# First expert stage of a four-layer vision tower: biases in a transfer of their own, second-layer weights asked for behind their products, rows stored by SyncE

## The chip, the cores and the metric

The kernel runs on one core of a Trainium2 chip. The metric is the device time of one execution in microseconds. TensorE does the matrix products, ScalarE the activations, VectorE the elementwise work and reductions, GpSimd smaller elementwise work and its own DMAs (gathers by index among them), and SyncE issues DMAs. In the profile they stand as PE (with PEld for its weight loads), ACT, DVE, POOL and SP; a name with q is an engine's instruction queue.

## What is computed

A batch of 32 images gives 49 patches each, 1568 tokens of width 192, in float32. Four layers of attention and feed-forward follow, with a layer norm behind every part. The change touches the feed-forward part of the first layer, a mixture of 32 experts of which each token takes two:

```python
scores = softmax(xt @ gate_w.T)
topk_w, topk_idx = top_k(scores, 2)              # weights then scaled to sum 1
h = gelu(einsum('nd,edh->enh', xt, W1) + b1)     # 192 -> 512
h = gelu(einsum('enh,ehg->eng', h, W2) + b2)     # 512 -> 512
z = einsum('eng,egb->enb', h, W3) + b3           # 512 -> 64
out_all = einsum('enb,ebo->eno', z, Wl) + bl     # 64 -> 192
y = (out_all of the two chosen experts * topk_w).sum(axis=1)
```

## The kernel before

The program has six stages, each ended by a barrier of all engines (`stage.__exit__`: the block's end at L324, the clearing of its semaphores at L326, a second barrier at L327). The second, `deep_experts`, is the one that changes. At its start `routing` sorts the tokens' choices by expert into tiles of 128 slots; each tile belongs to one expert, and for these inputs 38 tiles are worked on. `exp_of` holds the expert of each tile, `row_of` the token of each slot. `last` is one less than the number of tile pairs; the loops run over pairs, with u as the tile's parity, and nearly all buffers are double, indexed by u.

Per tile t the stage does the following, each step on the engine named:

- GpSimd gathers the 128 rows of `h_rows` into `xin` (`next_rows`, L928 to L933: wait for `x_ps`, copy one column of `row_of` to `row_next`, then an indirect DMA), four tiles ahead.
- TensorE transposes the rows (`turn`, L940 to L942, counted by `x_ps`), ScalarE copies them to `xT` (L1095).
- First layer on TensorE with `wA` (L948, L953, `h1_ps`); gelu with bias on ScalarE in four blocks into `hid` (`first_act`, L1102, `h1_made`).
- Second layer with `wB` (L1048, 16 products in float32, `h2_ps`); gelu with bias into `hid2` (`second_act`, L1108, `h2_made`).
- Third layer with `wC` (L1059, `z_ps`), ScalarE's copy (L1113) and VectorE's sum (L1146, `z_made`).
- Last layer with `wC` (L1066, `y_ps`); VectorE copies the result to `yo` (L1143, the very last one L1150, `y_made`), and it is stored to `slots_out` (`store_y`, L1159 to L1161).

TensorE's order in the loop (L1071 to L1078) is written out by hand: second layer of t, last layer of t - 1, first layer of t + 1, third layer of t, turn of t + 2. The weights of each tile come by three DMAs that SyncE issues, since they depend on the tile's expert: `load_a` (L995, 384 KB), `load_b` (L998, 1028 KB, the second layer's weights with the two bias vectors as 8 more columns of each row) and `load_c` (L1001, 224.5 KB). Each reads the expert's number with `value_load` first. SyncE works strictly in order:

```python
for u in range(2):
    t = i * 2 + u
    hold(sp, y_ps, t + 1)
    load_c(t + 1, 1 - u)
    hold(sp, h2_made, t + 1)
    load_b(t + 2, u)
    hold(sp, h1_ps, t + 2)
    load_a(t + 3, 1 - u)
```

`hold` waits for a semaphore and adds an instruction that does nothing, so that what follows is behind the wait. GpSimd's loop (L1164 to L1170) is `next_rows(t + 4)`, `store_y(t)`, a wait for the landing of that store, and a count on `y_left`, by which VectorE knows that a `yo` buffer is free. GpSimd also waits, ahead of its first gather, until `slots_out` has been cleared by SyncE's seven transfers (`cleared`). The later `middle_experts` stage has the same build in smaller form, with `store_y` on SyncE (L1217) and only gathers on GpSimd.

Of the kernel before, what the change touches and what calls it, by code (L numbers as in the profile page):

```python
# [47 lines left out]
SLOT = 128  # L48
# [109 lines left out]
def build(nc, d, out):  # L158
    top = ExitStack()
    with top:  # L160
        def sb(name, shape, dt=F32):
            return top.enter_context(nc.sbuf_tensor(name, shape, dt))
# [106 lines left out]
        wA = [sb(f"wA{u}", [128, FF + FF // 2]) for u in range(2)]  # L269
        wB = [sb(f"wB{u}", [128, 2056]) for u in range(2)]  # L270
        wC = [sb(f"wC{u}", [128, 4 * 64 + D + 1]) for u in range(2)]
# [686 lines left out]
        def deep_experts():  # L958
# [4 lines left out]
            with stage() as ctx:  # L963
                sem = lambda n: ctx.semaphore(f"e0_{n}")
                two = lambda n: [sem(n + "0"), sem(n + "1")]
                x_in, wa_in, wb_in, wc_in, y_out = map(two, "x_in wa_in wb_in wc_in y_out".split())
                x_ps, xT_made, h1_ps, h1_made, h2_ps, h2_made, z_ps, zhi_made, z_made, y_ps, y_made, y_left = map(
                    sem, "x_ps xT_made h1_ps h1_made h2_ps h2_made z_ps zhi_made z_made y_ps y_made y_left".split())
                softmax_scalar, place_tensor, _, place_pool, choose_vector, _, tables_made, listed = routing(0, sem)
# [12 lines left out]
                def _(sp):  # L982
# [19 lines left out]

                    load_a(0, 0)
                    load_b(0, 0)
                    load_c(0, 0)
                    load_a(1, 1)
                    load_b(1, 1)
                    hold(sp, h1_ps, 1)
                    load_a(2, 0)
                    with sp.Fori(0, last) as i:  # L1010
                        for u in range(2):
                            t = i * 2 + u
                            hold(sp, y_ps, t + 1)
                            load_c(t + 1, 1 - u)
                            hold(sp, h2_made, t + 1)
                            load_b(t + 2, u)
                            hold(sp, h1_ps, t + 2)
                            load_a(t + 3, 1 - u)
                    hold(sp, y_ps, last * 2 + 1)
                    load_c(last * 2 + 1, 1)  # L1020
                    hold(sp, wa_in[0], last * 16 + 32)

                @block.tensor
# [65 lines left out]
                def _(act):  # L1089
# [8 lines left out]
                    def first_act(t, u, nth):  # L1098
                        act.wait_ge(wb_in[u], nth * 16)
                        act.wait_ge(h1_ps, t + 1)  # L1100
                        for m in range(HB):
                            act.activation(hid[u][:, m, :], h1_at(m), ACT.Gelu,  # L1102
                                           bias=wB[u][:, 2048 + m:2049 + m]).then_inc(h1_made, 1)

                    def second_act(t, u):
                        act.wait_ge(h2_ps, t + 1)
                        for m in range(4):
                            ins = act.activation(hid2[u][:, m, :], h2_at(m), ACT.Gelu, bias=wB[u][:, 2052 + m:2053 + m])  # L1108
                        ins.then_inc(h2_made, 1)
# [23 lines left out]
                def _(dve):  # L1133
# [4 lines left out]
                    with dve.Fori(0, last + 1) as i:  # L1138
                        for u in range(2):
                            t = i * 2 + u  # L1140
                            dve.wait_ge(y_left, t + 1)
                            dve.wait_ge(y_ps, t + 1)
# [4 lines left out]
                                                     zhi[:, :], ALU.add, ALU.add).then_inc(z_made, 1)  # L1147
                    dve.wait_ge(y_left, last * 2 + 3)
                    dve.wait_ge(y_ps, last * 2 + 3)
                    dve.tensor_copy(yo[1][:, :], y_at).then_inc(y_made, 1)  # L1150

                @block.gpsimd
                def _(pool):
                    place_pool(pool)
                    last = before_last(pool)
                    pool.sem_inc(y_left, 3)
                    hold(pool, cleared, TMAX * SLOT // (64 * 16) * 16)

                    def store_y(t, u):  # L1159
                        hold(pool, y_made, t + 3)  # L1160
                        pool.dma_start(slots_out[ds(t * SLOT, SLOT), :], yo[u][:, :]).then_inc(y_out[u], 16)  # L1161

                    first_rows(pool)
                    with pool.Fori(0, last) as i:  # L1164
                        for u in range(2):
                            t = i * 2 + u
                            next_rows(pool, t + 4, u)
                            store_y(t, u)
                            hold(pool, y_out[u], i * 16 + 16)
                            pool.sem_inc(y_left, 1)  # L1170
                    for u in range(2):
                        store_y(last * 2 + u, u)
                    for u in range(2):
                        hold(pool, x_in[u], last * 16 + 32)
                        hold(pool, y_out[u], last * 16 + 16)

# [1272 lines left out]
def lay_out(i):  # L2449
# [50 lines left out]
    d["e0_a"] = ek(i["L0_ffn_W1"])  # L2500
    d["e0_b"] = np.concatenate([er(i["L0_ffn_W2"]), col(i["L0_ffn_b1"]), col(i["L0_ffn_b2"])], -1)
    wl = np.concatenate([i["L0_ffn_Wl"], i["L0_ffn_bl"][:, None]], 1)
# [22 lines left out]
```

## Time and profile before

| | |
|---|---|
| time, median of 3 runs | 1205.51 us (1203.58 to 1207.26) |
| the profiled execution's own time | 1212.47 us |
| its span, from the first instruction to the last | 1210.8 us |
| granted TensorE clock, mean over the span | 0.888 |
| TensorE busy | 964.9 us, 80% |
| VectorE, ScalarE, GpSimd busy | 382.4, 409.8, 373.7 us |
| second layer of the stage (L1048) | 1216 records, 145.8 us |
| DMA, whole program | 147.70 MB, mean 122 GB/s |
| `wB<-e_b` in the stage | 38 issues of 1028.0 KB, median 6.5 us to landing |
| `slots_out<-yo` by GpSimd | 38 issues of 96.0 KB, median 4.2 us to landing |

The profile shows one execution. Each row of a timeline has the start and the busy time in microseconds, the engine, the line of the kernel, the operation, what it writes and reads, how often it stands there, and in brackets how long the engine was idle before and what ended that. Landing is the time from a DMA's issue until its semaphore has the full count. "records" of a float32 product are two per `matmul` call.

### The profile page before, as it was taken

The numbers are of one execution on the slowest core, as the hardware profiler recorded it, in microseconds if no ns is written. First come the engines' busy times: TensorE is split into PE (matmuls) and PEld (weight loads), VectorE is DVE, ScalarE is ACT, GpSimd is POOL, SyncE is SP. The second block draws the span as 40 slices with busy tenths as digits, with TensorE's granted clock in tenths as the row PEclk, the third lists the DMA queues.
The fourth block names the chain that finished last, engine by engine and source line by source line (L and its number), as shares of the span: only waits on it lengthen the run. The fifth ranks groups of instructions, "written<-read, shape, count | busy, mean of one in ns | idle before, by whom it ended". The sixth has DMA issues, their size and how long they took to land. (4 is left out here: it accounts for less than half of the span.)

```text
span 1210.8 us, 24426 instructions
## 1 busy us (share of the span) xinstructions
PE 964.9 (80%) x8724; PEld 869.1 (72%) x8724; DVE 382.4 (32%) x955; ACT 409.8 (34%) x1037; POOL 373.7 (31%) x594
## 2 busy tenths in 40 slices
PE   5943999999998079989884986489999998538884
PEld 5942888888987068888773876378888887427774
DVE  3346010111011143544423000225666654441222
ACT  1210344444443034565532232234444432013331
POOL 0113122222222253342102211325555533223554
PEclk9975899999999577999986999679999998658998
DMA  7239588887886510000003785000000000025784
GB/s 223 86 68 241 171 271 269 274 265 259 279 269 201 140 30 20 19 19 15 12 6 121 251 250 186 11 6 6 11 11 11 11 6 6 6 89 174 216 248 125
DMA packets 50491, 147.70 MB, mean 122 GB/s; under 512 B 9802, under 2 KB 25910, under 8 KB 45112
## 3 DMA queue, kind: packets, MB, share of 16 engines
q1 hardware_dynamic: 40344, 129.20, 34.1%
q0 software_dynamic: 8736, 16.80, 4.8%
q10 hardware_dynamic: 1344, 0.78, 0.3%
q8 instruction: 45, 0.74, 0.2%
q14 instruction: 22, 0.18, 0.0%
HBM read 130.55 MB, written 16.20 MB: 121 GB/s over the span
## 5 line engine op out<-in xcount | busy, mean ns | idle before, releaser
L1048 PE MATMUL ps<-hid,wB 128*128 128x128 f32 x1216 | 145.8, 279 | 6.1 <-ACT hid L1102 6.0
L1048 PEld LDWEIGHTS ps<-hid,wB 128*128 128x128 f32 x1216 | 140.7, 194 | 10.7 <-ACT hid L1102 10.3
L948 PE MATMUL ps<-xT,wA 128*128 128x128 f32 x712 | 96.1, 284 | 0.0
L948 PEld LDWEIGHTS ps<-xT,wA 128*128 128x128 f32 x712 | 92.3, 201 | 0.2
L2274 POOL TENSOR_TENSOR big<-big 128x392 f32<-128x392 f32 x48 | 51.4, 1094 | 100.4 <-DVE big L2341 99.9
L1108 ACT ACTIVATE hid<-ps,wB 128x128 f32<-128x128 f32 x152 | 43.4, 369 | 108.4 <-PE ps L1048 108.4
L931 POOL COPY row_next<-row_of 128x1 int32 x50 | 9.2, 183 | 212.1 <-DMA slots_out<-yo 107.5
L918 POOL DMA_INDIRECT xin<-h_rows,row_next x50 | 49.0, 980 | 38.2 <-POOL row_next L931 37.5
L953 PE MATMUL ps<-xT,wA 64*128 64x128 f32 x712 | 60.0, 296 | 0.0
L1102 ACT ACTIVATE hid<-ps,wB 128x128 f32<-128x128 f32 x152 | 43.5, 369 | 40.5 <-DMA wB<-e_b 25.4
L1143 DVE COPY yo<-ps 128x192 f32<-128x192 f32 x38 | 13.6, 357 | 134.6 <-PE ps L1066 134.6
L940 PE MATMUL ps<-t_ident,xin 128*128 128x128 f32 x72 | 23.7, 330 | 37.5 <-DMA xin<-h_rows,row_of 17.1
L953 PEld LDWEIGHTS ps<-xT,wA 64*128 64x128 f32 x712 | 46.1, 190 | 9.0 <-issue 0.7
L1262 PE MATMUL ps<-wB,hid 128*128 128x192 f32 x192 | 39.4, 360 | 13.7 <-ACT hid L1292 13.5
L1146 DVE SCALAR_TENSOR_TENSOR zT<-ps,wC,zhi 64x128 f32<-64x128 f32 x38 | 13.0, 343 | 113.7 <-ACT zhi L1113 113.7
L1262 PEld LDWEIGHTS ps<-wB,hid 128*128 128x128 f32 x192 | 34.4, 208 | 16.5 <-ACT hid L1292 15.9
L1292 ACT ACTIVATE hid<-ps,wB 128x128 f32<-128x128 f32 x96 | 26.6, 376 | 57.8 <-DMA wB<-e_b 55.5
L940 PEld LDWEIGHTS ps<-t_ident,xin 128*128 128x128 f32 x72 | 10.4, 144 | 49.6 <-issue 21.9
L1621 PE MATMUL ps<-hT,t_wqk 96*128 96x196 f32 x192 | 42.5, 382 | 0.6 <-ACT hT L1769 0.6
L2043 PE MATMUL ps<-hT,t_wq 96*128 96x196 f32 x192 | 41.7, 365 | 0.0
L1407 PE MATMUL ps<-wB,hid 128*128 128x192 f32 x216 | 39.9, 335 | 1.1 <-issue 1.1
L1621 PEld LDWEIGHTS ps<-hT,t_wqk 96*128 96x128 f32 x192 | 38.6, 225 | 1.0 <-ACT hT L1769 0.9
(302 smaller groups left out, 2051.5 us busy)
## 6 DMA issues: line engine op xcount, KB each, us to landing
wB<-e_b SPq DMA_DIRECT2D x38, 1028.0 KB, 6.5
wA<-e_a SPq DMA_DIRECT2D x36, 576.0 KB, 4.8
wA<-e_a SPq DMA_DIRECT2D x39, 384.0 KB, 6.4
wB<-e_b SPq DMA_DIRECT2D x16, 675.0 KB, 5.8
wB<-e_b SPq DMA_DIRECT2D x18, 576.0 KB, 5.1
wC<-e_c SPq DMA_DIRECT2D x38, 224.5 KB
slots_out<-common SPq DMA_DIRECT2D x7, 768.0 KB, 13.1
slots_out<-yo POOLq DMA_DIRECT2D x38, 96.0 KB, 4.2
```

What stands on the lines that cost most here:

```text
L918: pool.indirect_dma_start(xin[u][:, :], None, h_rows, bass.IndirectOffsetOnAxis(index, 0)).then_inc(x_in[u], 16)
L940: pe.transpose(ps[:, bank, 0:SLOT], x[:, 0:128], ident[:, :])
L948: pe.matmul(out_of(m), w[:, m * 128:(m + 1) * 128], x[:, 0, :], start=(m < 2), stop=False, skip_group_check=True)
L953: mm = pe.matmul(out_of(m), w[p:p + 64, o:o + 128], x[p:p + 64, 1, :], start=False, stop=True, skip_group_check=True)
L1048: mm = pe.matmul(h2_at(m), w2[:, k, m * 128:(m + 1) * 128], hid[u][:, k, :], start=(k == 0 and m == 0), stop=(k == 3), skip_group_check=True)
L1102: act.activation(hid[u][:, m, :], h1_at(m), ACT.Gelu, bias=wB[u][:, 2048 + m:2049 + m]).then_inc(h1_made, 1)
L1108: ins = act.activation(hid2[u][:, m, :], h2_at(m), ACT.Gelu, bias=wB[u][:, 2052 + m:2053 + m])
L1262: mm = pe.matmul(y_at(u), hid[u][:, k, :], w2[:, k, :], start=(k == 0), stop=(k == FM - 1))
L1407: mm = pe.matmul(y_at(u), hid[u][:, k, :], w2[:, k, :], start=(k == 0), stop=(k == FM - 1))
L1621: mm = pe.matmul(part(bank, n % 2, 128, CW), w[:, k, n * 128:(n + 1) * 128], x[:, k, :], start=(k == 0), stop=(k == 1))
L2043: mm = pe.matmul(part(bank, ab, 128, CW), w[:, k, h * 256 + ab * 128:h * 256 + (ab + 1) * 128], hT[u % 2][:, k, :], start=(k == 0), stop=( ...
L2274: ins = pool.tensor_tensor(x, x, y, ALU.add)
```

## The change

The eight bias columns leave `wB` for buffers of their own (`bias12`), loaded by a new small DMA `load_d` (128 rows of 32 bytes) with semaphores `wd_in`. ScalarE's first activation waits for `wd_in` in place of `wb_in`. In SyncE's loop the load of b waits for the second layer's products (`h2_ps`) in place of ScalarE's activations (`h2_made`), and the order of the loop becomes b, d, a, c, store. The rows are stored by SyncE in place of GpSimd; GpSimd's loop only gathers. VectorE waits for the landing of the stores itself (`y_out`), and the wait for the cleared `slots_out` moves to SyncE. `y_left` goes.

```diff
-        wB = [sb(f"wB{u}", [128, 2056]) for u in range(2)]
+        wB = [sb(f"wB{u}", [128, 2048]) for u in range(2)]
+        bias12 = [sb(f"bias12_{u}", [128, 8]) for u in range(2)]
...
-                    load_a(0, 0)
-                    load_b(0, 0)
-                    load_c(0, 0)
-                    load_a(1, 1)
-                    load_b(1, 1)
+                    def load_d(t, u):
+                        sp.dma_start(bias12[u][:, :], piece("e0_d", t)).then_inc(wd_in[u], 16)
+
+                    def store_y(t, u):
+                        hold(sp, y_made, t + 3)
+                        sp.dma_start(slots_out[ds(t * SLOT, SLOT), :], yo[u][:, :]).then_inc(y_out[u], 16)
+
+                    for u in range(2):
+                        sp.sem_inc(y_out[u], 16 + 16 * u)
+                    for u in range(2):
+                        load_a(u, u)
+                        load_d(u, u)
+                        load_b(u, u)
+                        if u == 0:
+                            load_c(0, 0)
+                    hold(sp, cleared, TMAX * SLOT // (64 * 16) * 16)
                     hold(sp, h1_ps, 1)
                     load_a(2, 0)
+                    hold(sp, y_ps, 1)
+                    load_c(1, 1)
                     with sp.Fori(0, last) as i:
                         for u in range(2):
                             t = i * 2 + u
-                            hold(sp, y_ps, t + 1)
-                            load_c(t + 1, 1 - u)
+                            hold(sp, h2_ps, t + 1)
+                            load_b(t + 2, u)
                             hold(sp, h2_made, t + 1)
-                            load_b(t + 2, u)
+                            load_d(t + 2, u)
                             hold(sp, h1_ps, t + 2)
                             load_a(t + 3, 1 - u)
-                    hold(sp, y_ps, last * 2 + 1)
-                    load_c(last * 2 + 1, 1)
+                            hold(sp, y_ps, t + 2)
+                            load_c(t + 2, u)
+                            store_y(t, u)
+                    for u in range(2):
+                        store_y(last * 2 + u, u)
                     hold(sp, wa_in[0], last * 16 + 32)
+                    for u in range(2):
+                        hold(sp, y_out[u], last * 16 + 32 + 16 * u)
...
-                        act.wait_ge(wb_in[u], nth * 16)
+                        act.wait_ge(wd_in[u], nth * 16)
                         act.wait_ge(h1_ps, t + 1)
                         for m in range(HB):
                             act.activation(hid[u][:, m, :], h1_at(m), ACT.Gelu,
-                                           bias=wB[u][:, 2048 + m:2049 + m]).then_inc(h1_made, 1)
+                                           bias=bias12[u][:, m:m + 1]).then_inc(h1_made, 1)
...
-                            dve.wait_ge(y_left, t + 1)
+                            dve.wait_ge(y_out[1 - u], i * 16 + 16)
...
-                    pool.sem_inc(y_left, 3)
-                    hold(pool, cleared, TMAX * SLOT // (64 * 16) * 16)
-
-                    def store_y(t, u):
-                        hold(pool, y_made, t + 3)
-                        pool.dma_start(slots_out[ds(t * SLOT, SLOT), :], yo[u][:, :]).then_inc(y_out[u], 16)
-
                     first_rows(pool)
                     with pool.Fori(0, last) as i:
                         for u in range(2):
-                            t = i * 2 + u
-                            next_rows(pool, t + 4, u)
-                            store_y(t, u)
-                            hold(pool, y_out[u], i * 16 + 16)
-                            pool.sem_inc(y_left, 1)
-                    for u in range(2):
-                        store_y(last * 2 + u, u)
+                            next_rows(pool, i * 2 + u + 4, u)
                     for u in range(2):
                         hold(pool, x_in[u], last * 16 + 32)
-                        hold(pool, y_out[u], last * 16 + 16)
```

## Rows read from the trace of the kernel before

**Rows 1.** The page, busy times and slices: busy us, share, instructions; tenths busy.
```profile
PE 964.9 (80%) x8724; PEld 869.1 (72%) x8724; DVE 382.4 (32%) x955; ACT 409.8 (34%) x1037; POOL 373.7 (31%) x594
...
DMA  7239588887886510000003785000000000025784
```
**Rows 2.** Stretches of time: busy by engine (PE, PEld, DVE, ACT, POOL), clock, DMA.
```profile
135.00:260.00 125.00, 120.79 (x1109) 110.72 (x1109) 12.61 (x36) 53.79 (x184) 31.43 (x54) 1.00 0.84 271
260.00:380.00 120.00, 114.00 (x1051) 104.84 (x1050) 12.25 (x35) 50.50 (x172) 29.37 (x51) 1.00 0.81 267
```
**Rows 3.** Timeline: last-layer products, four of 39.
```profile
132.32 0.49 PE L1066 MATMUL ps<-wC,zT 65*128 65x192 f32 x2
...
262.69 0.33 PE L1066 MATMUL ps<-wC,zT 65*128 65x192 f32 x1
...
374.87 0.49 PE L1066 MATMUL ps<-wC,zT 65*128 65x192 f32 x2
...
381.38 0.49 PE L1066 MATMUL ps<-wC,zT 65*128 65x192 f32 x2
```
**Rows 4.** Waits from 135 to 260 us: total us, times, longest.
```profile
POOL row_next L931 <- DMA slots_out<-yo: 65.8, 17, 6.1
...
ACT hid L1102 <- DMA wB<-e_b: 19.4, 12, 2.3
```
**Rows 5.** Waits from 260 to 380 us.
```profile
ACT hid L1102 <- DMA wB<-e_b: 5.9, 5, 1.6
PE ps L940 <- DMA xin<-h_rows,row_next: 5.8, 9, 1.1
```
**Rows 6.** Timeline of two slots, from 200 to 215 us.
```profile
200.38 0.49 PE L1066 MATMUL ps<-wC,zT 65*128 65x192 f32 x2
...
201.73 0.34 SPq L1001 DMA_DIRECT2D wC<-e_c  x1
...
202.98 0.33 SPq L998 DMA_DIRECT2D wB<-e_b  x1
...
204.22 0.33 SPq L995 DMA_DIRECT2D wA<-e_a  x1
...
210.34 1.14 ACT L1102 ACTIVATE hid<-ps,wB 128x128 f32<-128x128 f32 x4 [1.34 <-DMA wB<-e_b]
...
210.76 3.65 PEld L1048 LDWEIGHTS ps<-hid,wB 128*128 128x128 f32 x32 [0.28 <-ACT hid L1102]
...
214.44 0.49 PE L1066 MATMUL ps<-wC,zT 65*128 65x192 f32 x2
```
**Rows 7.** Line L998 (load of b), issues from 135 to 260 us.
```profile
DMA to landing us min/median/max: 5.4/7.0/7.7
```
**Rows 8.** Line L998 (load of b), issues from 260 to 380 us.
```profile
DMA to landing us min/median/max: 5.0/5.8/7.3
```
**Rows 9.** Line L995 (load of a), issues from 135 to 260 us.
```profile
DMA to landing us min/median/max: 5.4/6.6/7.8
```
**Rows 10.** Timeline of the stage's end.
```profile
391.24 0.36 DVE L1150 COPY yo<-ps 128x192 f32<-128x192 f32 x1 [0.78 <-POOLq L132]
...
403.12 1.02 POOL L1848 DMA_INDIRECT found<-slots_out,slot_of  x1 [9.60 <-POOLq L327]
```
**Rows 11.** Line L324 from 385 to 410 us: min/median/max ns, first and last start.
```profile
L324 POOLq DRAIN  x1: 6434/6434/6434, 394.9 to 394.9; - x1
```
**Rows 12.** Line L324 from 740 to 770 us, the middle stage's end.
```profile
L324 POOLq DRAIN  x1: 1527/1527/1527, 741.4 to 741.4; - x1
```
**Rows 13.** Timeline of the middle stage's end.
```profile
752.77 0.36 DVE L1316 TENSOR_TENSOR yo<-ps,wB 128x192 f32<-128x192 f32 x1 [6.22 <-PE ps L1262]
...
756.73 0.96 POOL L2258 DMA_INDIRECT found<-slots_out,slot_of  x1 [19.48 <-POOLq L327]
```
**Rows 14.** Timeline of SyncE in the middle stage: a store and the next load.
```profile
689.63 0.36 SPq L1217 DMA_DIRECT2D slots_out<-yo  x1
690.82 0.33 SPq L1213 DMA_DIRECT2D wB<-e_b  x1
```

More of the change, by code:

```diff
@@ L965, in deep_experts @@
                 two = lambda n: [sem(n + "0"), sem(n + "1")]
-                x_in, wa_in, wb_in, wc_in, y_out = map(two, "x_in wa_in wb_in wc_in y_out".split())
-                x_ps, xT_made, h1_ps, h1_made, h2_ps, h2_made, z_ps, zhi_made, z_made, y_ps, y_made, y_left = map(
-                    sem, "x_ps xT_made h1_ps h1_made h2_ps h2_made z_ps zhi_made z_made y_ps y_made y_left".split())
+                x_in, wa_in, wb_in, wc_in, wd_in, y_out = map(two, "x_in wa_in wb_in wc_in wd_in y_out".split())
+                x_ps, xT_made, h1_ps, h1_made, h2_ps, h2_made, z_ps, zhi_made, z_made, y_ps, y_made = map(
+                    sem, "x_ps xT_made h1_ps h1_made h2_ps h2_made z_ps zhi_made z_made y_ps y_made".split())
                 softmax_scalar, place_tensor, _, place_pool, choose_vector, _, tables_made, listed = routing(0, sem)
@@ L1107, in second_act @@
                         for m in range(4):
-                            ins = act.activation(hid2[u][:, m, :], h2_at(m), ACT.Gelu, bias=wB[u][:, 2052 + m:2053 + m])
+                            ins = act.activation(hid2[u][:, m, :], h2_at(m), ACT.Gelu, bias=bias12[u][:, 4 + m:5 + m])
                         ins.then_inc(h2_made, 1)
@@ L1147, in _ @@
                                                      zhi[:, :], ALU.add, ALU.add).then_inc(z_made, 1)
-                    dve.wait_ge(y_left, last * 2 + 3)
+                    dve.wait_ge(y_out[1], last * 16 + 32)
                     dve.wait_ge(y_ps, last * 2 + 3)
@@ L2500, in lay_out @@
     d["e0_a"] = ek(i["L0_ffn_W1"])
-    d["e0_b"] = np.concatenate([er(i["L0_ffn_W2"]), col(i["L0_ffn_b1"]), col(i["L0_ffn_b2"])], -1)
+    d["e0_b"] = er(i["L0_ffn_W2"])
+    d["e0_d"] = np.concatenate([col(i["L0_ffn_b1"]), col(i["L0_ffn_b2"])], -1)
     wl = np.concatenate([i["L0_ffn_Wl"], i["L0_ffn_bl"][:, None]], 1)
```

## The prediction

> **What bounds the kernel now.** I read the page first: TensorE is busy for 80% of the span, and in the DMA row of the slices (30.3 us each) the longest stretch at 7 and 8 is slices 6 to 12, from 151 to 363 us [rows 1]. That stretch is the first expert stage, the only place that the change touches. The table by stretches of time gives what is left there: between 135 and 380 us TensorE works 234.8 of 245 us at full clock, and the DMA engines are 81 to 84% busy [rows 2]. So two resources are near their limit, and the question is which wait sets the length of a slot (one tile of 128 rows, 38 of them).
>
> I measure slots from one last-layer product to the next, and count from its start, L. From L = 132.32 to 381.38 there are 36 slots in 249.06 us: 6.92 us each, and with the short last one 37 of 6.90. The shortest ordinary ones, as 374.87 to 381.38 (6.51), show the floor of TensorE, 6.5 us [rows 3]. The excess over the floor is 37 x 0.40 = 14.8 us.
>
> The waits tell two kinds of slot apart. Up to 260 us ScalarE waits for the wB transfer 12 times (19.4 us), and TensorE in turn for ScalarE. After 260 us the wB waits shrink to 5.9 us, but TensorE waits 5.8 us for gathered rows (xin) [rows 4, 5]. The second kind has its cause on GpSimd, which gathers and stores: ahead of its gathers it stood 65.8 us in the first part alone waiting for stores to land [rows 4].
>
> A late slot followed step by step [rows 6]: L = 200.38; SyncE issues c at 201.73, b at 202.98 (L + 2.60), a at 204.22. b's data let ScalarE start at 210.34, 7.36 later; TensorE's second layer starts 0.42 behind it, and the last-layer product 3.68 after that, at 214.44. The ring closes over two slots: 2.60 + 7.36 + 0.42 + 3.68 = 14.06 us, 7.03 a slot. It binds when b takes more than 6.3 us to land. The median of b's landing is 7.0 us before 260 us and 5.8 us after [rows 7, 8]; with 2.5 for the average issue the ring gives 6.8 for the first part (measured 6.86: 19 slots from 132.32 to 262.69 [rows 3]) and less than the floor for the second, where the rows were late instead.
>
> The stage's end is the third piece. The last copy to yo starts at 391.24, and GpSimd's first work of the next stage stands at 403.12 [rows 10]. In between GpSimd's queue is in a drain of 6.43 us, begun at 394.9, and the barrier of all engines can come only behind it [rows 11].
>
> **Part 1: stores leave GpSimd.** GpSimd loses 38 stores (0.58 us each) and the waits for their landing; it keeps 40 gathers. A gather is then asked for as soon as the turn of its slot is done, some 4 us behind L, and its rows are used two slots later, so some 9 us are there for it. The 5.8 us of TensorE waits for rows go.
>
> The drain shortens. GpSimd's drain takes 6.43 us after 78 DMAs of its own (40 gathers, 38 stores), and at the end of the middle stage, where it has 18 gathers behind it, 1.53 us [rows 11, 12]: 82 and 85 ns per DMA. That makes 3.3 us for 40, and it now starts when the last gather has landed, near 383 us (the last one needs only the turn of the tile before last), so it is over before the last copy. What is late next is the last store itself: in the middle stage, where SyncE stores, the last copy starts at 752.77 and GpSimd's next work at 756.73, 3.96 us later [rows 13]. Here the same way takes 403.12 − 391.24 = 11.88 us [rows 10]. That is 7.9 us of gain; the other engines resume 0.8 us before GpSimd here and may not gain that part, so 7.1 to 7.9, and I take 7.3. If the drain had a fixed part that stays on the path, the gain would be 0; the proportion above speaks against it.
>
> **Part 2: stores join SyncE's order.** SyncE's loop is now b, d, a, c, store; so ahead of b(t+2) stand c(t+1) and the store, not c alone. Naming the wait for the second layer's products (h2_ps) ahead of b instead of ScalarE's (h2_made) gains nothing: SyncE reaches that line after c, which waits for the later last-layer product, and by the time b goes, at 202.98, both conditions are true: b follows c by SyncE's own step of 1.25 us and a follows b by 1.24 [rows 6]. A store reads no expert number; its step behind c is an estimate, c's issue of 0.34 and about 0.15 for the wait and the address, as the copy is done by then. In the middle stage a load follows a store by 690.82 − 689.63 = 1.19 us [rows 14]. So c at L + 1.35, store at L + 1.85, b at L + 3.05. b is asked for 0.45 us later than now, d at L + 4.3, a at L + 5.5 (now L + 3.84), done at 5.9; the next c's condition falls due at L + 7.0, so SyncE itself has 1.1 us to spare. Cost bounds for the store in this place: 0.3 us (its issue alone) to 1.2 us (a whole step), I take 0.45 net.
>
> a(t+3) is used at the first layer two slots on, L + 13.3. Landing takes 5.4 to 7.8 us [rows 9], so at worst L + 13.3: no cost for most, 0.1 us at the edge. VectorE's copy now waits for the store of two slots before: issued at L + 1.85 and landed some 7 us later like its neighbours in the queue, needed at L + 13.6; nothing is queued behind it. The wait for the cleared rows moves from GpSimd to SyncE ahead of a(2), which goes at 125.6, when clearing is long over. Two more issues at the stage's start delay b(0) from 105 to about 107.5 us for a use at 126.6. All three cost nothing.
>
> **Part 3: biases apart.** ScalarE's first activation waits for d (128 rows of 32 bytes), TensorE for b itself. d is 1.24 us behind b in the same queue. That the queue serves in order shows in a's landing: 384 KB, issued 1.24 behind b, takes 6.6 us where b's 1028 KB take 7.0 [rows 7, 9]. So d lands with or behind b; I add 0.15 us (0 to 1.2). The gain that the change could bring here, TensorE no longer held the 0.42 us of ScalarE's first block, would need d to land first.
>
> The Trainium skill (DMA: Bandwidth & Descriptors, Queues, rings and completion order) says that a completion increment lands only after every earlier write of the same DMA engine. By that rule d can't pass b, and the trace's landings of a agree; if it did not hold here, the 0.42 would come off the ring.
>
> **Sum for a slot.** Twice the slot = 3.0 (b's average issue) + landing + 0.15 + 0.42 + 3.68. For the landing I take 5.9 to 6.3: the gather now travels in the later part of b's time, as in the second part of the stage (5.8), and the store no longer mixes in from a queue of its own, but goes in order before b. That gives 6.58 to 6.78, and as late and early slots don't average out against a floor of 6.5, I take **6.70**. The saving is 37 x 0.20 = 7.4 us. Against the profiled execution: 1212.5 − 7.3 − 7.4 = 1197.8; that one ran 7.0 us over the median of the three runs, so **1190.8 us**.
>
> **Rivals.**
> - Full floor: d lands early enough, or b in 5.5 us, and every slot takes 6.5 us: 14.8 + 7.3 = 22.1 us, 1183.4. For it: TensorE alone needs no more. Against: the DMA engines would have to be 88% busy (0.83 x 6.90 / 6.5). 0.15.
> - Only the end gains: b's later request takes back what the rows' waits give, slot 6.9: 1198.2. 0.17.
> - The drain stays (a fixed cost of GpSimd's DMA use), slots as forecast: 1198.1. 0.13.
> - Slower: the b request is the one mechanism. SyncE asks for b behind c and the store, and ScalarE's start hangs on d behind b. With the first part's landing of 7.0 everywhere and d 0.5 late, twice the slot is 3.0 + 7.0 + 0.5 + 4.1 = 14.6, 7.3 a slot: +14.8 − 7.3 = +7.5 us, 1213. It costs more than the end gives from a slot of 7.1 us on, that is, when b and d together take over 7.1 us to land. 0.10.
>
> **How the numbers follow.** Forecast 1190.8, chance 0.45 (its own range 1185 to 1196). Low end 1183 from the full floor, high end 1204, into the slower rival (slot 7.05), since the two middle rivals at 1198 lie inside. About 0.3% (3.6 us) is what a measurement can tell from no change: faster, below 1201.9, takes the forecast, the floor and nearly all of the two at 1198: 0.85. Within: 0.08. Slower: 0.07.
>
> **What would show it.** Right: GpSimd's last drain short and before the barrier, next stage within 4 us of the last copy; no TensorE wait on xin after the first tiles; SyncE's order c, store, b with b near L + 3.05; ScalarE's first activation waiting for bias12. Wrong: slots of 7 us with waits on bias12 or wB (the slower rival), b issued later than L + 3.5, the wait for d well behind b, or a GpSimd drain of 6 us still on the path.

## The result

| | before | after |
|---|---|---|
| median of 20 executions each, same chip | 1205.29 us (1200.35 to 1217.68) | 1199.44 us (1190.55 to 1210.55) |
| ratio | | 0.9944, 95% interval 0.9917 to 0.997 |
| the profiled execution's own time | 1212.47 us | 1192.93 us |

The change gives about 6.7 us (0.0056 x 1205). The ratio is taken over the fast executions of each kernel alone, the medians over all, which is why the medians differ by a little less, 5.85 us. The forecast was 1190.8, a gain of 14.7: right in direction, but more than double what came. The time is inside the range, near the one that the rival "only the end gains" gave (1198.2).

The two profiled executions differ by 19.5 us, but only 6.15 of that arise in this stage: L begins at 132.32 before and 132.36 after, and the next stage's first gather stands at 403.12 and 396.97. The rest lies behind this stage, where the code is the same, and executions of one kernel spread by as much. So I compare this stage by its slots and its end, and the whole kernel by the ratio.

### The profile page after: what moved, and what is told of

It is laid out like the page before. It is cut to its first block and busy times, and to the rows that moved or that the text cites. A ratio compares the mean times of both kernels' runs of the same rounds, so it can differ in the third digit from the quotient of the medians.

```text
span 1191.1 us, 24596 instructions
## 1 busy us (share of the span) xinstructions
PE 955.6 (80%) x8724; PEld 858.5 (72%) x8724; DVE 382.8 (32%) x955; ACT 409.3 (34%) x1037; POOL 350.9 (29%) x556
## 5 line engine op out<-in xcount | busy, mean ns | idle before, releaser
L1127 ACT ACTIVATE hid<-ps,bias 128x128 f32<-128x128 f32 x152 | 43.4, 369 | 98.9 <-PE ps L1067 98.9
L1121 ACT ACTIVATE hid<-ps,bias 128x128 f32<-128x128 f32 x152 | 43.5, 369 | 52.4 <-DMA bias<-e_d 46.3
L1297 ACT ACTIVATE hid<-ps,wB 128x128 f32<-128x128 f32 x96 | 26.6, 375 | 56.7 <-DMA wB<-e_b 53.5
L1853 POOL DMA_INDIRECT found<-slots_out,slot_of x32 | 31.9, 997 | 27.6 <-POOLq L328 16.6
```

Of the source, the lines that this page charges most:

```text
L1121: act.activation(hid[u][:, m, :], h1_at(m), ACT.Gelu, bias=bias12[u][:, m:m + 1]).then_inc(h1_made, 1)
L1853: pool.indirect_dma_start(found[u % 2][:, k, j, :], None, slots_out, bass.IndirectOffsetOnAxis(slot_of[:, k, u * CT + j:u * CT + j + 1], 0 ...
```

## The profile after

The end of the stage, from the timeline and from the rows of the block's end (line L325: ns min/median/max, first and last start):

```profile
392.92 0.36 DVE L1169 COPY yo<-ps 128x192 f32<-128x192 f32 x1 [0.69 <-PE ps L1085]
...
396.97 0.96 POOL L1853 DMA_INDIRECT found<-slots_out,slot_of  x1 [16.61 <-POOLq L328]
```
```profile
L325 POOLq DRAIN  x1: 3331/3331/3331, 385.4 to 385.4; - x1
...
L325 SPq DRAIN  x1: 7/7/7, 395.2 to 395.2; - x1
```

GpSimd's drain is 3.33 us, begun 7.5 us ahead of the last copy, and the barrier waits for SyncE. The last copy is followed by the next stage 4.05 us later, where it was 11.88 [rows 10]. This part gained 7.8 us.

The slots gained nothing. L, the start of a last-layer product, runs from 132.36 to 389.26, 37 slots of 6.94 us (before, from 132.32 to 387.60, 6.90):

```profile
132.36 0.49 PE L1085 MATMUL ps<-wC,zT 65*128 65x192 f32 x2
...
389.26 0.49 PE L1085 MATMUL ps<-wC,zT 65*128 65x192 f32 x2
```

The stretches of time say the same against [rows 2]: TensorE no busier, the DMA engines at 84 and 85% where they were at 84 and 81.

```profile
135.00:260.00 125.00, 119.96 (x1103) 110.11 (x1104) 12.61 (x36) 53.53 (x183) 20.82 (x36) 1.00 0.84 270
260.00:380.00 120.00, 114.72 (x1046) 104.21 (x1045) 11.91 (x34) 50.43 (x172) 20.47 (x36) 1.00 0.85 268
```

The waits from 135 to 380 us (us in total, times, longest), against [rows 4, 5]:

```profile
POOL row_next L932 <- PE ps L943: 187.4, 36, 11.6
...
ACT hid L1121 <- DMA bias<-e_d: 45.1, 28, 2.6
...
PE ps L1067 <- ACT hid L1121: 10.1, 17, 1.3
```

GpSimd waits only for the turn, and no row has TensorE waiting for gathered rows. But ScalarE's wait for a transfer has grown from 19.4 + 5.9 to 45.1 us, now for the small one, and TensorE waits behind it. Two slots of the timeline show where SyncE is:

```profile
200.33 0.49 PE L1085 MATMUL ps<-wC,zT 65*128 65x192 f32 x2
...
201.60 0.33 SPq L1002 DMA_DIRECT2D wC<-e_c  x1
202.23 0.35 SPq L1009 DMA_DIRECT2D slots_out<-yo  x1
...
204.08 0.34 SPq L999 DMA_DIRECT2D wB<-e_b  x1
205.24 0.33 SPq L1005 DMA_DIRECT2D bias<-e_d  x1
206.48 0.33 SPq L996 DMA_DIRECT2D wA<-e_a  x1
...
207.56 0.49 PE L1085 MATMUL ps<-wC,zT 65*128 65x192 f32 x2
...
208.84 0.33 SPq L1002 DMA_DIRECT2D wC<-e_c  x1
209.42 0.36 SPq L1009 DMA_DIRECT2D slots_out<-yo  x1
210.59 0.33 SPq L999 DMA_DIRECT2D wB<-e_b  x1
210.85 1.14 ACT L1121 ACTIVATE hid<-ps,bias 128x128 f32<-128x128 f32 x4 [1.95 <-DMA bias<-e_d]
```

In the second slot b is asked at L + 3.03, as forecast. In the first it is L + 3.75: between the store and b lies the turn of SyncE's loop, 0.7 us, once in two slots. In the kernel before the same turn lies between a and c, where SyncE waits for TensorE anyway. From b's request to ScalarE's start it takes 6.31 us on the mean (31 slots; before 6.88), so ScalarE starts 9.70 us behind L, and the ring is 9.70 + 0.42 + 3.68 = 13.80, 6.90 a slot. The landings of b and of d, all slots:

```profile
DMA to landing us min/median/max: 4.8/5.1/7.2
```
```profile
DMA to landing us min/median/max: 4.1/4.5/6.5
```

d, 4 KB, takes 4.5 us, nearly as long as the 1024 KB of b ahead of it, and it is what ScalarE waits for. It is asked 1.16 us behind b, so by the medians it lands 0.56 us behind b (1.16 + 4.5 − 5.1).

## The experiments

The table has all kernels whose whole time compares, each timed beside the kernel before; each slot is that of one profile. Of the edits only the lines that tell are shown, and the table gives the whole order of a slot. The requests of b are medians behind L, in the first and second slot of the loop's pair (the stores are GpSimd's in "before" and "only biases apart"). "ScalarE" is the start of the activation that uses this b or its biases, behind the same L, mean of 31 slots; where ScalarE's wait for a transfer sets the slots, the ring gives (ScalarE + 4.10) / 2 as the slot, 4.10 being the 0.42 and 3.68 us behind it. "End" is the time from the last copy to the next stage. "Gain" is worked out from one profile: 37 x (6.90 − slot) + 11.88 − end.

| kernel | SyncE's order | b asked at | ScalarE | slot | end | gain | ratio, 95% |
|---|---|---|---|---|---|---|---|
| before | c, b, a, turn | 2.60 / 2.43 | 9.40 | 6.90 | 11.88 | | |
| after | c, store, turn, b, d, a | 3.75 / 3.03 | 9.70 | 6.94 | 4.05 | 6.2 | 0.9944 (0.9917 to 0.997) |
| the same again | | 3.76 / 3.03 | 9.68 | 6.91 | 4.04 | 7.3 | 0.9929 (0.9894 to 0.9963) |
| turn moved | c, store, b, d, a, turn | 3.20 / 3.27 | 10.02 | 7.06 | 4.02 | 1.8 | 0.998 (0.9948 to 1.0012) |
| the same again | | 3.20 / 3.27 | 9.98 | 7.11 | 4.01 | 0.1 | 1.0 (0.9965 to 1.0034) |
| biases back | c, store, turn, b, a | 3.49 / 3.04 | 9.75 | 6.93 | 4.03 | 6.7 | 0.9941 (0.991 to 0.9973) |
| only biases apart | c, b, d, a, turn | 2.60 / 2.43 | 9.05 | 6.78 | 11.75 | 4.5 | 0.9968 (0.9937 to 0.9999) |
| b first | b, c, d, store, a, turn | 1.05 / 0.96 | 9.02 | 6.67 | 4.02 | 16.2 | 0.9841 (0.9794 to 0.9888) |
| store last | c, b, d, a, store, turn | 2.62 / 2.43 | 9.05 | 6.63 | 4.01 | 17.8 | 0.9825 (0.9772 to 0.9878) |
| pause ahead of b | c, pause, b, d, a, store, turn | 3.31 / 3.07 | 9.42 | 6.85 | 4.02 | 9.8 | 0.9899 (0.9812 to 0.9985) |
| pause behind b | c, b, pause, d, a, store, turn | 2.79 / 2.48 | 8.98 | 6.63 | 4.02 | 17.8 | 0.9851 (0.9765 to 0.9937) |
| store last, biases back | c, b, a, store, turn | 2.61 / 2.45 | 9.45 | 6.75 | 4.00 | 13.5 | 0.9834 (0.9781 to 0.9886) |
| store last, d first | c, d, b, a, store, turn | 3.83 / 3.62 | 8.63 | 6.53 | 4.02 | 21.4 | 0.9817 (0.978 to 0.9854) |
| after, d first | c, store, turn, d, b, a | 4.62 / 4.12 | 8.97 | 6.84 | 4.04 | 10.2 | 0.9933 (0.9896 to 0.997) |
| drain held back | as after | 3.76 / 3.03 | | 6.94 | 7.38 | 3.0 | 0.9969 (0.9935 to 1.0002) |

A gain of 1 us is 0.0008 of the time. Turned into ratios so, the gains lie inside the intervals of the last column, but for one just outside (store last, biases back: 0.9888, interval to 0.9886, the largest difference from a ratio, 0.0054). So what is measured for the whole kernel is in the main what this stage shows. The two pairs of repeated kernels differ by 0.03 and 0.05 us in their slots; differences of that size say nothing here.

**The loop's turn.** SyncE's loop begins with c and the store, so that the turn lies behind a.

```diff
+                    next_weights(0, 0)
+                    with sp.Fori(0, last - 1) as i:
                         for u in range(2):
+                            finish(i * 2 + u, u)
+                            next_weights(i * 2 + u + 1, 1 - u)
```

> The changed kernel with SyncE's loop cut at another place: its turn lies between a and c, as in the kernel before, no longer between the store and b. Theory A (the request time of b sets the slot; the loop's turn makes b 0.7 us late in every second slot, 3.75 in place of 3.03 us behind L): b at L + 3.05 in both kinds of slot, slots of 6.77 us in place of 6.94, some 6 us less than the changed kernel, ratio to the kernel before 0.989. Theory B (the transfers themselves set the slot, the DMA engines being 85% busy, whatever the time of the request): slots stay at 6.9, ratio 0.994.

The edit did what it says, yet the kernel is slower than the one after the change, not faster. The requests of b are even, but only 0.15 us earlier on the mean, and from b to ScalarE's start it now takes 6.78 us. A second time, to see whether that was one odd execution:

> The kernel with the loop's turn between a and c (order c, store, b, d, a), a second time and unchanged, since its first profile gave a slot of 7.06 us and a ratio of 0.998 against 0.989 expected, while the order c, b, d, a, store with its turn in the same place gave 6.63. The two differ only in where the store stands. If a store ahead of b is what costs (b asked 0.6 to 0.7 us later, and the store's packets in the queues ahead of b's), the slot is again 7.0 to 7.1 and the ratio 0.996 to 1.000. If the first was an outlier, the slot is 6.8 to 6.9 and the ratio 0.990 to 0.993.

It was not: slot 7.11. So the turn delays b in every second slot, but no run shows that this costs anything. In the kernel after the change ScalarE starts 9.66 us behind L in the slots with b at 3.75, and 9.72 in those with b at 3.03 (means of 15 and 16). Why ScalarE starts still later with the turn moved (10.0) stays open; what the profiles show is b's landing, a median of 6.4 us there and 5.1 after the change.

**The biases.** Back into wB, in the order after the change (ScalarE waits for wB, no d; b now waits for ScalarE's reading of the old biases):

```diff
-                            load_b(t + 2, u)
                             hold(sp, h2_made, t + 1)
-                            load_d(t + 2, u)
+                            load_b(t + 2, u)
```

> The changed kernel with the biases back in b's rows: no small transfer, one step less on SyncE, ScalarE waits for wB. Theory A (d lands just behind b and costs little; the request of b is what counts): slots 6.85, ratio 0.992. Rival C (the small transfer, with its wait behind b, is what ate the gain): slots 6.7, ratio 0.987.

No difference from the kernel after the change. And that part alone, on the kernel before:

```diff
                             load_b(t + 2, u)
+                            load_d(t + 2, u)
```

> The kernel before with the biases apart and nothing else: stores stay on GpSimd, b is asked for at L + 2.5 as before, d one step behind it, a one more. Theory A: ScalarE waits for d some 0.1 to 0.3 us longer than for b, slots 6.95 to 7.0, GpSimd's drain stays at 6.4 us on the path: 2 to 4 us more than the kernel before, ratio 1.002 to 1.003. If the split by itself helps, the ratio is below 1.

I expected a loss; the slot is 6.78, 0.12 shorter, and the ratio's interval ends just below 1. TensorE's and GpSimd's waits for rows and stores are still there (waits, 135 to 375 us), so ScalarE was not the only one to set the slot:

```profile
POOL row_next L932 <- DMA slots_out<-yo: 89.9, 22, 6.6
...
ACT hid L1109 <- DMA bias<-e_d: 16.7, 13, 1.9
...
PE ps L941 <- DMA xin<-h_rows,row_next: 3.9, 7, 1.0
```

**No small transfer at all.** The loop leaves out load_d, so most tiles get the biases of others and the output is wrong; only this stage's slots are read.

```diff
-                            hold(sp, h2_made, t + 1)
-                            load_d(t + 2, u)
```

> The changed kernel without the small transfer in the loop: the biases of the first two tiles serve all others, so the output is not the reference's. TensorE waits for b itself, ScalarE for nothing; a and the next requests come 1.15 us earlier. Theory A: ring 3.4 + 5.9 (b alone) + 3.7 (no ScalarE block behind it) = 13.0, slots of 6.6, ratio 0.985. If d cost nothing: 6.9, ratio 0.994.

Slot 6.71, still not the floor: ScalarE no longer waits for a transfer, but TensorE waits for b itself, asked at 3.50 and 3.04 us. The slot is 0.23 shorter than after the change. That is near half of the 0.42 us of ScalarE's first block, which a ring over two slots would gain when TensorE alone waits; with the biases inside b, where there is no d either but ScalarE waits, it was not gained (6.93). This points to ScalarE's wait for what comes with b as the cost, whether the biases travel in b or behind it; b is also asked 0.12 us earlier on the mean, and the two were not separated. The waits, 135 to 380 us:

```profile
PEld ps L1065 <- ACT hid L1119: 8.2, 14, 1.3
...
PE ps L1065 <- DMA wB<-e_b: 3.5, 7, 1.0
```

**SyncE's order.** b as the first of a slot, then the store as the last of a slot:

```diff
+                        hold(sp, h2_ps, t + 1)
+                        load_b(t + 2, u)
+                        hold(sp, y_ps, t + 1)
+                        load_c(t + 1, 1 - u)
```

> The changed kernel with SyncE's loop in the order b, c, d, store, a: b really is asked for right behind the second layer's products, about L + 1.1 in place of 3.4. Theory A: its data are there before they are wanted, slots of 6.5 to 6.6 us, 13 us less than the changed kernel, ratio 0.983. Theory B: slots stay near 6.9, ratio 0.994. Should SyncE's five steps (5 x 1.2 us and a turn of 0.7) become the limit, slots of 6.6 to 6.8.

```diff
+                        load_a(t + 3, 1 - u)
+                        if store:
+                            store_y(t - 1, 1 - u)
```

> The changed kernel with SyncE's loop in the order c, b, d, a, store: only the request of b moves, back to where the kernel before had it (L + 2.5 in place of 3.4 on the mean), the store goes behind a. Theory A (ring over two slots: request of b + time to ScalarE's start + 4.1 us; the change lost its gain by the later request): ring 2.5 + 6.3 + 4.1 = 12.9, slots of 6.6 to 6.7, 9 to 12 us less than the changed kernel, ratio 0.985 to 0.987. Theory B (the DMA engines' work sets when b is ready, 9.7 us behind L, whenever it is asked for): slots 6.9, ratio 0.994.

Both beat both kernels. With the store last, b goes at 2.6 and 2.4 us as in the kernel before, ScalarE starts 6.53 us later, and the ring gives (2.52 + 6.53 + 4.10) / 2 = 6.58. Measured are 37 slots of 6.63, less than the 6.70 forecast for the change: the gain is there once nothing stands between c and b.

```profile
133.20 0.49 PE L1092 MATMUL ps<-wC,zT 65*128 65x192 f32 x2
...
378.55 0.49 PE L1092 MATMUL ps<-wC,zT 65*128 65x192 f32 x2
```

"Only biases apart" has b at the same 2.60 and 2.43 and ScalarE at the same 9.05, but its stores are GpSimd's and its slot is 6.78. So taking the stores off GpSimd is worth 0.15 us a slot, 5.6 us in all, where it delays nothing in SyncE's order.

Asking b 1.5 us earlier still brings no more: ScalarE starts 9.0 us behind L in both. With b first the DMA engines are at 88 and 89%, and c, now behind b, is late (stretches of time, then waits from 135 to 380 us):

```profile
135.00:260.00 125.00, 122.82 (x1144) 114.28 (x1143) 13.30 (x38) 54.35 (x185) 21.79 (x37) 1.00 0.88 280
260.00:375.00 115.00, 112.37 (x1052) 104.29 (x1049) 11.90 (x34) 50.68 (x173) 19.66 (x34) 1.00 0.89 279
```
```profile
ACT hid L1128 <- DMA bias<-e_d: 26.9, 25, 2.0
...
PE ps L1085 <- DMA wC<-e_c: 3.8, 12, 1.0
```

**Store or pause.** "Turn moved" and "store last" differ only in the store's place, and by 0.43 to 0.48 us a slot. A store ahead of b delays the requests of b, d and a, and it puts 96 KB into the queues ahead of b. A pause, an unused reading of the expert's number, does only the first. The edits are against "store last":

```diff
+                        piece("e0_b", t + 2)
                         load_b(t + 2, u)
                         hold(sp, h2_made, t + 1)
```

> The kernel with the order c, b, d, a, store, with a pause in the place where the kernels with long slots have the store: SyncE reads the expert's number once more, unused, ahead of b. No byte moves, but b, d and a are asked some 0.7 us later, at about 3.2, 4.4 and 5.6 us behind the last layer's start, as in the kernel with the order c, store, b, d, a and its turn behind a (slots of 7.06 and 7.11). Theory D (what costs is the store's data in the queues ahead of b's): slot 6.60 to 6.72, b to ScalarE's start down from 6.53 to 5.7 to 6.0, ratio 0.980 to 0.987. Theory R (what costs is the time at which b, d and a are asked): slot 7.0 to 7.1, ScalarE's start near 10.0 behind the last layer's start, ratio 0.996 to 1.001.

and behind b it delays only d and a:

```diff
                         load_b(t + 2, u)
+                        piece("e0_d", t + 2)
                         hold(sp, h2_made, t + 1)
```

> The same with the pause behind b, ahead of d: b is asked at 2.5 us, as with the store last, d and a at about 4.4 and 5.6. It tells whose request counts, if one does. If the time of b counts, or the data of the store ahead of it: slot 6.60 to 6.70, ratio 0.981 to 0.987. If it is the time of the small transfer d or of a: slot 6.9 to 7.1 by the whole 0.7 us on ScalarE's start or half of it, ratio 0.991 to 1.001.

Neither theory of the first has it whole: b is asked 0.6 to 0.7 us later and the slot is 6.85, 0.22 longer. That is one half of the difference; the other 0.21 to 0.26 comes with the store itself. From b's request to ScalarE's start it takes 6.21 us with the pause ahead of b and 6.78 and 6.74 with the store there, at nearly the same time of request (3.19 and 3.24 us on the mean). The second is clear: d at 4.2 to 4.5 and a at 5.4 to 5.8 cost nothing, the slot is 6.63. So it is b's own request that counts, at a little over half its delay on ScalarE's start (9.05 to 9.42), and the store ahead of it. How the store lengthens b's way is not shown; that its 96 KB stand in the queues ahead of b's is the likely reason. ScalarE's waits, pause ahead of b and pause behind it:

```profile
ACT hid L1129 <- DMA bias<-e_d: 32.3, 19, 2.9
```
```profile
ACT hid L1129 <- DMA bias<-e_d: 21.6, 16, 2.4
```

**The biases once more, with the store last** (the edit against "store last").

```diff
-                        load_b(t + 2, u)
                         hold(sp, h2_made, t + 1)
-                        load_d(t + 2, u)
+                        load_b(t + 2, u)
```

> The changed kernel with SyncE's order of a slot c, b, a, store (the store behind everything), and with the biases back in wB: no transfer d, b asked behind the reading of the biases, ScalarE's first layer waits for wB. SyncE steps between the product of the first layer and a are fewer than in the kernel with c, b, d, a, store by one (1.15 us), and b should be asked at 2.4 to 2.6 us after a slot's last layer begins as there. Theory T (in this stage the slot follows what stands ahead of b on SyncE, not where the biases travel): slot 6.62 to 6.70, ratio to before 0.982 to 0.986, as with the biases apart and the store last (6.63, 0.9825). Rival R (b's transfer ends only just before ScalarE needs the biases, and the biases apart are worth what the kernel of before shows for them, 6.90 - 6.78 = 0.12 us a slot): slot 6.75 or more, ratio 0.986 to 0.990.

Undecided: the profile's slot (6.75) is the rival's, the ratio (0.9834) the theory's, and its interval holds both. ScalarE starts at 9.45 with the biases in b and at 9.05 with them apart, and the same two values stand in the table for "before" and "only biases apart"; the step of SyncE that d takes also moves a back, and the two were not separated. With the store ahead of b ("after" and "biases back", 9.70 and 9.75) the difference is gone.

**The small transfer ahead of the big one.** With the store last, against that kernel:

```diff
-                        hold(sp, h2_ps, t + 1)
-                        load_b(t + 2, u)
                         hold(sp, h2_made, t + 1)
                         load_d(t + 2, u)
+                        load_b(t + 2, u)
```

> The kernel with the order c, b, d, a, store and d put ahead of b: c, d, b, a, store. b is asked one step of SyncE later, at about 3.6 to 3.8 us after the last layer begins, later than in the changed kernel (3.39 on the mean), but with no store ahead of it, d at about 2.5 and a as before. It tells what of the changed kernel's slot is the request time of b and what is the store that stands ahead of b. Theory T1 (the slot follows the request of what ScalarE or the second layer waits for last): ScalarE starts early on d, and then the second layer waits for b: landing 5.0 to 5.8 after 3.7 is 8.7 to 9.5, less one slot of 6.9 is 1.8 to 2.6 after the last layer begins plus nothing, which is earlier than the second layer's earliest start (3.6): then the slot is as with the store last or shorter, 6.55 to 6.65, ratio 0.980 to 0.984. Theory T2 (the small transfer lands with the big one whatever the order, since the queue still carries a, c and b of the slot ahead, so that a later b only moves the rest): slot 6.65 to 6.8, ratio 0.984 to 0.989. Theory T3 (request time of b counts whole, as in the forecast's sum, half of 1.2 us): slot 7.2, ratio above 1.0.

Slot 6.53, slightly under the first theory's lower bound; the kernel has the lowest time of all that compute the whole function, 1183.65 us against 1205.83 for the kernel before beside it, though its ratio (0.9817) is not told apart from that with the store last (0.9825). b is asked later than in the kernel after the change (3.72 us against 3.39 on the mean), yet nearly nothing waits: ScalarE's only wait at its first activation is for TensorE, and TensorE is busy for 239.2 of 240 us (waits; stretches of time; landing of b):

```profile
ACT hid L1127 <- PE ps L954: 28.1, 37, 0.8
```
```profile
135.00:260.00 125.00, 124.88 (x1170) 116.77 (x1169) 13.66 (x39) 56.68 (x193) 22.00 (x38) 1.00 0.83 277
260.00:375.00 115.00, 114.37 (x1074) 106.60 (x1073) 12.24 (x35) 51.93 (x177) 19.69 (x34) 1.00 0.86 287
```
```profile
DMA to landing us min/median/max: 4.8/5.0/6.1
```

And the same exchange as the one edit to the kernel after the change:

> The changed kernel with one edit: the small transfer d is asked ahead of b, not behind it (order c, store, d, b, a; the loop's turn still between the store and what follows). Theory Q (ScalarE of the changed kernel waits since d, asked behind b, has its packets behind those of b in the same queues and lands with it; ahead of b it is free of it, as where the order c, d, b, a, store gave 6.53 us a slot and no wait of ScalarE for a transfer): d is then asked where b was, at 3.0 and 3.75 us, and ScalarE has stopped waiting or nearly so; b is asked at 4.2 and 4.9 us, its landing is 4.8 to 5.0, and the second layer wants it 2.9 us behind the next slot's last layer, that is 9.4 us behind this one's at a slot of 6.5, so that in every second slot TensorE waits some 0.3 to 0.5 us for wB. Slot 6.65 to 6.75, ratio to before 0.984 to 0.988, the rows of ScalarE waiting for the biases under 10 us where the changed kernel has 45. Rival S (the store ahead and the loop's turn are what cost, whichever small transfer goes first): slot 6.85 to 6.95, ratio 0.991 to 0.996, and the waits stay.

The mechanism is as theory Q says, the size is not. The first row is d's landing, 1.6 us where it was 4.5 behind b; then TensorE's wait for b from 135 to 380 us, and the timeline from 145 to 162 us, two slots that wait:

```profile
DMA to landing us min/median/max: 1.5/1.6/2.6
```
```profile
PE ps L1066 <- DMA wB<-e_b: 7.0, 7, 2.0
```
```profile
148.65 1.14 ACT L1120 ACTIVATE hid<-ps,bias 128x128 f32<-128x128 f32 x4 [0.73 <-PE ps L954]
...
150.03 3.83 PE L1066 MATMUL ps<-hid,wB 128*128 128x128 f32 x32 [0.36 <-DMA wB<-e_b]
...
153.70 0.49 PE L1084 MATMUL ps<-wC,zT 65*128 65x192 f32 x2
...
155.83 1.14 ACT L1120 ACTIVATE hid<-ps,bias 128x128 f32<-128x128 f32 x4 [0.79 <-PE ps L954]
...
157.62 3.83 PE L1066 MATMUL ps<-hid,wB 128*128 128x128 f32 x32 [0.83 <-DMA wB<-e_b]
```

ScalarE starts as soon as the first layer is done, but the second layer begins 1.38 and 1.79 us behind ScalarE's start, where it is 0.8 to 0.9 in nearly all slots of "store last, d first", which wait for nothing. The b of these two was asked 4.69 and 4.80 us behind its L and has not landed. Of the seven waits in the row, six are for a b asked at 4.6 us or later. Over 32 slots, those that use such a b take 7.10 us on the mean, and those whose b was asked near 4.12 take 6.61. So the changed kernel is caught both ways: d behind b holds ScalarE, and d ahead of b makes b late, because the store and the turn already stand ahead of both. Slot 6.84 instead of the 6.65 to 6.75 expected, and a ratio (0.9933) like that of the changed kernel.

**The drain.** GpSimd waits for the last stores before its block ends, so that its drain starts late, with everything else the same:

```diff
                         hold(pool, x_in[u], last * 16 + 32)
+                        hold(pool, y_out[u], last * 16 + 32 + 16 * u)
```

> The changed kernel in which GpSimd, with its gathers alone, also waits for the last stores to land before it ends its part, so that its drain starts behind them. If the drain's place on the path is what the stage's end had cost: drain of 3.33 us begun near 395, next stage 3.3 us later than in the changed kernel, ratio 0.997. If the drain runs down while GpSimd waits: no difference, ratio 0.994.

```profile
L325 POOLq DRAIN  x1: 3331/3331/3331, 394.4 to 394.4; - x1
```
```profile
392.08 0.36 DVE L1169 COPY yo<-ps 128x192 f32<-128x192 f32 x1 [0.68 <-PE ps L1085]
...
399.46 0.96 POOL L1854 DMA_INDIRECT found<-slots_out,slot_of  x1 [18.54 <-POOLq L328]
```

The same 3.33 us now stand on the path, and the way from last copy to next stage is 7.38 us, 3.3 longer. So the end's gain of 7.8 has these two parts, the shorter drain (3.1 us) and its earlier start (3.3), and a third of 1.3 us: with GpSimd's stores the drain began 3.7 us behind the last copy [rows 10, 11], and here, where GpSimd also waits for the last store, it begins 2.3 us behind it. Most of that is the store's issue, 1.74 us behind the last copy in the kernel before (first row) and 0.61 here (second, timeline from 390 us):

```profile
392.98 0.54 POOL L1161 DMA_DIRECT2D slots_out<-yo  x1 [0.21 <-issue]
```
```profile
392.69 0.33 SPq L1009 DMA_DIRECT2D slots_out<-yo  x1
```

**The change once more**, for the spread of its slots beside these:

> The changed kernel once more, for the spread of its slots between executions: slots of 6.94 within 0.05 if one profile stands for all, ratio 0.994.

Slot 6.91, requests alike.

## Why the prediction was right in one part and wrong in the other

- **The end, 7.3 us: right.** Measured 7.8 in the profile (the interval taken was 7.1 to 7.9). 82 to 85 ns per DMA of GpSimd gave 3.3 us for 40, measured 3.33, and the last store is what is late next. The experiment with the drain held back shows that its start counts as much as its length.
- **Stores off GpSimd: right.** No waits of TensorE for rows.
- **d with b: right in kind, too small in size.** The small transfer lands with the big one, which the forecast gave as the reason why ScalarE's first block stays in the ring. It was priced at 0.15 us behind b; by the medians it is 0.56.
- **The step that failed: the store's place ahead of b in SyncE's order, priced at 0.45 us net.** The sum took that for b's request and let b's landing become shorter (5.9 to 6.3), since the store "goes in order before b". With the 0.15 for d that puts ScalarE's start at 9.05 to 9.45 us behind L. Measured are 9.70, and 9.05 with the store behind a. So the store ahead of b costs 0.65 us on ScalarE's start where the loop's turn follows it, and 0.95 where the turn lies elsewhere. A pause of like length ahead of b costs 0.37; by the slots (6.63, 6.85, 7.06 to 7.11) the later request is one half and the store itself the other. The saving of 7.4 us in the slots did not come.
- **A term of that sum was wrong as well: b's average request, 3.0 us.** It was 3.39. The slots without the turn have b at 3.03, as forecast; the others have 3.75, past the L + 3.5 that the forecast named as a sign of being wrong. I followed every instruction that SyncE issues ahead of b, but not the turn of its loop, which the new order puts between the store and b. With 3.39 and the measured 6.31 the same sum gives 6.90, which fits, but by luck: with the turn moved, the request is at 3.24 and the slot longer, not shorter. A sum that adds a request and a landing as if one did not change the other does not hold in these runs: ScalarE's start is 9.0 with b asked at 1.0 or at 2.5, and 9.7 with b at 3.03 or at 3.75.
- **Rivals.** "Only the end gains", which had 0.17, is what happened. Its mechanism, b's later request, is by the pause one half of it; the other half is the store itself, which it did not name. The full floor, 1183.4, was reached by another order, with d ahead of b: 1183.65, with the DMA engines at 83 and 86%, where I had argued that it would need 88%.

The Trainium skill (DMA: Bandwidth & Descriptors, Queues, rings and completion order) says that a completion increment is written only after every earlier write of its DMA engine. The traces fit that: d's landing takes 4.5 us when it is asked behind b, and 1.6 us when it is asked ahead of it.

## What to carry to other kernels

When an order of requests is written out for an in-order engine, put what nobody waits for (the store) behind what the next slot needs: here that was worth 0.31 us a slot (6.94 to 6.63), and 0.43 to 0.48 with the loop's turn at the same place in both. Count everything between the condition and the request, the loop's own turn included. A request later by 0.7 us does not simply add 0.7 us: ask how its landing changes.

A small transfer that is waited for is better asked ahead of the big one: 4 KB took 4.5 us behind 1024 KB and 1.6 us ahead. In both orders tried this shortened the slot by 0.10 us, which is too little for the whole kernel's time to show.

The drain that ends GpSimd's block grew in proportion to the software DMAs issued in it (6.43 us after 78, 3.33 after 40, 1.53 after 18). Let it start early.

## What was not expected of the hardware

- A transfer of 1024 KB asked 1.5 us earlier (1.0 against 2.5 us behind L) let ScalarE start no earlier (9.0 in both): its landing took a median of 7.1 us against 6.2.
- A store of 96 KB ahead of it in SyncE's order costs more than its 0.6 us of SyncE's time: 0.21 to 0.26 us a slot beyond what a pause of like length does.
- With d ahead of b and the store last, b's landing is short and even: 4.8 to 6.1 us, median 5.0, where it was 4.9 to 7.7, median 6.2, with d behind it. b is also asked 1.2 us later there; the two were not separated.
- SyncE's loop turn adds 0.7 us from the store to b (1.84 against 1.17), but 0.46 us in the kernels whose loop has no d (1.63 against 1.17).
